# Four graph layers on one core: edge chunks padded to 128 instead of 256, and layer 2 multiplied ahead of its gathers

## The chip, the cores and the metric

One NeuronCore of one Trainium2 chip runs the whole program. The metric is the device time of one execution in microseconds (us).

## The reference, cut to what matters

3125 nodes with 256 features and 50000 edges with a weight each; the edges come sorted by `dst`. Four layers, each on `relu(layernorm(x))` and each added to `x`:

```python
h = relu(layernorm(x)); x = x + L0(h)   # segment_sum over src of ew * (h @ W)[dst], + bias
h = relu(layernorm(x)); x = x + L1(h)   # two graph convolutions without edge weights, gelu, layernorms, a skip path
h = relu(layernorm(x)); x = x + L2(h)   # gcn_conv, leaky, gcn_conv with edge weights
h = relu(layernorm(x)); x = x + L3(h)   # attention: scores per edge, softmax by src, weighted sum by dst

def gcn_conv(x, src, dst, ew, W, b):          # layer 2; layer 1 has the same form with weight 1
    h = x @ W                                 # loops (i, i) with weight 1 are added to the edges
    norm = dis[src_f] * ew_f * dis[dst_f]     # dis = 1/sqrt(sum of weights into the node)
    return segment_sum(h[src_f] * norm[:, None], dst_f) + b
```

## The kernel before

The 3125 nodes are 25 tiles of 125 rows (`TILES`, `P`), and `x` stays on the chip. In the setup the edges are sorted into slots, once by source and once by target. A **chunk** is 128 slots, one edge on each partition, and all edges of a chunk belong to one node tile. Each tile's edges are padded to whole pairs of chunks (`PAIR = 256`), which gives `CHUNKS = 440` for any input, 220 pairs, and `STEPS = 28` groups of 16 chunks. The pairs behind the last tile's edges hold padding only, whose index is row 0. Counted from the inputs, the edges fill all chunks but the last 34 of the order by source, and all but the last 30 of the order by target. Within those, half-empty pairs are padding too.

The setup computes ranks and positions, and scatters the edge records by one-hot products: `put` (L735, L737) issues 700 products (350 from each line) whose right side and result are `CHUNKS` columns wide.

The four layers read rows of neighbours from tables in HBM by **seven gather passes**, here named A to G, each over all chunks:

- A: layer 0, by source, 256 wide (`sum_over_edges`), with the aside `targets`;
- B: layer 1, by target, 257 wide, with the asides `skip_path` and `weights_d`; C: layer 1, 512 wide;
- D, E: layer 2, by target, 256 wide (`sum_projected`);
- F: layer 3, scores by source, 258 wide; G: layer 3, weighted sum by target, 515 wide.

In each pass POOL issues one indirect DMA per chunk into one of 16 buffers `G` (`gathers`, L883); a quarter of four buffers is let go when `stage` (L863) holds the next four columns of indices, which waits for the sums of four chunks, 12 behind. DVE builds a one-hot selector per chunk (`build_selector`, L895 or L897), PE multiplies it with the gathered rows into one of four PSUM banks (L949), starting at the even and stopping at the odd chunk of a pair, and DVE adds the bank to the node tile's rows (L982). Which tile, is read from memory into a register (`tile_of`, L902: a register load with some register operations and an assertion) once per pair; it stands in DVE's program ahead of the wait for the sum. In B and A further work is interleaved by hand, step by step (`beside`): the asides' one-hot rows of chunk numbers (L1349), four rows of slots (L1341), and the products of both (L1331), all `CHUNKS` wide where they count chunks.

`sum_projected` (D and E) gathers rows that are not yet multiplied with the layer's weight: PE sums each chunk transposed (two products, L1214), ACT evicts a pair's sums (L1258), PE multiplies them with the weight (two products, L1223), and DVE deposits the pair's result (L1485 in D, L1530 in E) with one tile load per pair. The nodes' own rows go the same way in small steps beside (L1231, L1238, L1263, L1267). Ahead of D stands `layer_norm("ln3")`, whose ACT row L520 writes 25 tiles that SP stores as table3. Between D and E a block applies the bias (L1503) and the bend (L1508) on DVE and the scale on ACT (L1519), and SP stores table4 (25 DMAs, L1526).

F and G select the own tile's rows of scores on PE (`expand`, L1586 and L1589, with a tile load on PE per pair), turn a 128 by 128 block (L1571), score on DVE (L1605), and in G multiply on PE (L1860) and add per pair on DVE (L1915, with DVE's own tile load per pair). F stages its index columns on ACT six chunks ahead. Between F and G a combine step works over the pairs (rows of 220, L1786 to L1832), and `project("l3h")` normalises, turns, multiplies and finishes 25 tiles (L1094, L1033, L1076, L1045, L1835).

Of the kernel before, what the change touches and what calls it, by code (L numbers as in the profile page):

```python
# [27 lines left out]
I32 = mybir.dt.int32  # L28
# [6 lines left out]
D = 256  # L35
# [9 lines left out]
PAIR = 2 * SLOTS  # L45
CHUNKS = 2 * (EDGES // PAIR + TILES)
PAIRS = CHUNKS // 2
STEPS = -(-CHUNKS // GROUP)
# [92 lines left out]
def gnn(nc, x_in, src_in, dst_in, ew_in, L0_W, L0_b, g1, be1, g2, be2, Wm1, bm1, W1, b1, W2, b2, Wm2, bm2,  # L141
        Ws, bs, L2_W1, L2_b1, L2_W2, L2_b2, L3_Ws, L3_Wt, L3_wa, L3_Wfc, L3_bfc, out):
    ctx = ExitStack()
    with ctx:
# [39 lines left out]

        dst_tile = flat[:, 7792:7792 + PAIRS]
        dst_tile_i = sb("dst_tile_i", [1, PAIRS], I32)
        src_tile_i = sb("src_tile_i", [1, PAIRS], I32)
        src_tile = sb("src_tile", [128, PAIRS])
# [80 lines left out]
        diag = aflat[0:TILES, 9100:9100 + TILES]  # L269
        atleast = aflat[0:TILES, 8800:8800 + PAIRS]  # L270
# [96 lines left out]
        def slots_by(nodes_i, name, local, tile_of_pair, tile_i, part, chunk, address=None):  # L367
# [11 lines left out]
            def count_dve(dve):  # L379
# [8 lines left out]
                for b in range(TILES):  # L388
# [3 lines left out]
                    if b:  # L392
# [5 lines left out]
                link(dve, nc.vector.tensor_scalar(bucket_c, bank[0][0:TILES, 0:1], 1.0 / PAIR,  # L398
                                                  (PAIR - 1.0) / PAIR - 0.5 + 0.5 / PAIR, ALU.mult, ALU.add))
# [4 lines left out]
                nc.vector.tensor_scalar(diag, ident[0:TILES, 0:TILES], first_c, float(PAIR), ALU.mult, ALU.mult)\  # L404
                    .then_inc(counted, 1)
                nc.vector.tensor_scalar(atleast, iota_n[0:TILES, 0:PAIRS], first_c, None, ALU.is_ge)\
# [4 lines left out]
                link(dve, nc.vector.tensor_scalar(tile_of_pair, bank[3][:, 0:PAIRS], -1.0, None, ALU.add))  # L411
                nc.vector.tensor_copy(tile_i[0:1, :], tile_of_pair[0:1, :])
# [45 lines left out]
            def on_pe(pe):  # L458
# [10 lines left out]
                nc.tensor.matmul(bank[3][:, 0:PAIRS], ones[0:TILES, :], atleast, start=True, stop=True)\  # L469
# [395 lines left out]

        def stage_on_scalar(act, index, released, before):
# [54 lines left out]
        def sum_over_edges(table, width, weight=None, by_source=False, biases=(), dest=None, aside=(), prelude=None,  # L921
                           epilogue=None):
# [9 lines left out]
            before2 = before // 2  # L932

            with nc.Block() as block:
# [36 lines left out]
                def _(dve):  # L971
# [4 lines left out]
                    def add(it, r):  # L976
                        pair = it * (GROUP // 2) + (before2 + r // 2)
# [28 lines left out]
        def project(name, src, kt, w, n, bias, finish, on_scalar, aug=None, scale=None, store=None,  # L1006
                    narrow=None, stats_of=None, touch=None, norm=None, norm_src=None, normed=False):
# [18 lines left out]
            with nc.Block() as block:  # L1026
# [87 lines left out]
                def _(dve):  # L1114
# [22 lines left out]
                    if norm is not None and not normed:  # L1137
                        norm_vector(dve, norm_src, width, seen, rooted, None, own)
# [36 lines left out]

        turned_sum = hflat[:, 0:NPS * 2 * P].rearrange("p (a b) -> p a b", a=NPS)
        evicted, pair_projected = sem("evicted"), sem("pair_projected")
        through = [0]

        def sum_projected(table, w, weight, biases, own_rows, deposit, clear=None):  # L1180

# [779 lines left out]
```

## Time and profile before

| | us |
|---|---|
| median of 3 runs | 5173.63 (5167.24 to 5174.33) |
| profiled execution, own time | 5181.72 |
| its span in the trace | 5179.9 |
| granted TensorE clock, mean of the span | 0.955 of full |

The span runs from the first to the last instruction on the core; the time of an execution holds some 2 us around it. Busy times of engines overlap, and they are shares of the whole, not of a pass. Where the trace gives instructions of a sequencer (DVEq for VectorE's, PEldq for TensorE's), these are register work and waits ahead of the engine, and are not counted as busy.

### The profile page before, as it was taken

To read this page: it belongs to the slowest core of one execution; us is meant where nothing else is said; L and a number is where in the kernel's file an instruction comes from. 1 tells how busy PE (TensorE), PEld (TensorE's weight loads), DVE (VectorE), ACT (ScalarE), POOL (GpSimd) and SP (SyncE) were. 2 spreads that over 40 slices of the span, in tenths; PEclk is the share of its full clock that TensorE was granted. 3 is DMA by queue.
4 is the path that set the end of the run, shared out by engine and by line. 5 is a ranking of instruction groups with operands and counts; after the bars stand their busy time and mean duration, and the time that the engine had idled before them with its cause. 6 is when DMAs were issued, how large, how long until landed. Compare 5 with 4: busy or idle time off the path is not lost. (4 is left out here: it accounts for less than half of the span.)

```text
span 5179.9 us, 97582 instructions
## 1 busy us (share of the span) xinstructions
PE 4382.6 (85%) x18313; PEld 2925.5 (56%) x18314; DVE 2777.5 (54%) x8188; ACT 1792.2 (35%) x6652; POOL 3259.3 (63%) x3315
## 2 busy tenths in 40 slices
PE   2999899939999888888958886788878999789996
PEld 1666555515666322222557774677746888567774
DVE  5666877737777344443334444344434555366664
ACT  5433222222332000000222222122226777567774
POOL 3883777727777357773047774677726777367774
PEclk9999999959999799999989999999999999999998
DMA  2100333353333557774023335333343333567776
GB/s 77 27 2 8 98 103 104 103 61 99 103 103 103 74 173 210 210 210 109 0 86 105 105 105 87 103 105 105 105 55 113 104 105 105 68 178 201 204 203 147
DMA packets 222430, 564.94 MB, mean 109 GB/s; under 512 B 60037, under 2 KB 90975, under 8 KB 222358
## 3 DMA queue, kind: packets, MB, share of 16 engines
q0 software_dynamic: 183200, 521.31, 40.6%
q1 hardware_dynamic: 35338, 41.38, 2.5%
q10 hardware_dynamic: 3820, 1.43, 0.1%
q8 instruction: 28, 0.46, 0.0%
q14 instruction: 44, 0.36, 0.0%
HBM read 530.23 MB, written 33.43 MB: 109 GB/s over the span
## 5 line engine op out<-in xcount | busy, mean ns | idle before, releaser
L883 POOL DMA_INDIRECT G<-table,stage x2200 | 2105.5, 957 | 1249.6 <-issue 663.6
L949 PE MATMUL bank<-G,sel 128*125 128x256 f32 (+2 forms) x2640 | 1059.3, 488 | 146.4 <-DMA G<-table,stage 98.1
L949 PEld LDWEIGHTS bank<-G,sel 128*125 128x125 f32 x2640 | 447.4, 193 | 884.7 <-issue 479.7
L1331 PE MATMUL bank<-G,acc 125*128 125x440 f32 x1600 | 727.9, 536 | 82.4 <-ACT acc L1367 82.4
L1214 PE MATMUL bank<-sel,G 128*128 128x125 f32 x3520 | 551.7, 284 | 251.0 <-DMA G<-table,stage 188.8
L1214 PEld LDWEIGHTS bank<-sel,G 128*128 128x128 f32 x3520 | 482.1, 192 | 344.1 <-issue 198.6
L883 POOL DMA_INDIRECT G<-table_src,stage x440 | 434.0, 986 | 219.9 <-issue 128.7
L1367 ACT ACTIVATE acc<-acc,G 125x128 f32<-125x128 f32 x800 | 281.8, 392 | 721.7 <-DVE acc L1341 707.0
L883 POOL DMA_INDIRECT G<-table_pt,stage x440 | 424.8, 965 | 154.9 <-issue 130.3
L982 DVE TENSOR_TENSOR acc<-bank,acc 125x257 f32 (+1 forms) x440 | 246.1, 559 | 488.9 <-PE bank L949 485.5
L1258 ACT ACTIVATE hbuf<-bank 128x250 f32<-128x250 f32 x440 | 166.7, 379 | 916.0 <-PE bank L1214 916.0
L1223 PE MATMUL bank<-l2w,hbuf 128*125 128x256 f32 x1760 | 454.3, 381 | 0.0
L1589 PE MATMUL bank<-G,ident 128*128 128x258 f32 x1320 | 398.6, 383 | 0.0
L591 POOL DMA_INDIRECT records_s<-acc x225 | 293.1, 1303 | 148.4 <-issue 148.4
L1331 PEld LDWEIGHTS bank<-G,acc 125*128 125x128 f32 x1600 | 299.2, 190 | 137.8 <-ACT acc L1367 83.8
L1349 DVE TENSOR_SCALAR G<-iota_n,G 125x440 f32<-125x440 f32 x800 | 371.8, 465 | 0.0
L1586 PE MATMUL bank<-acc 125*128 x880 | 292.4, 414 | 43.9 <-issue 15.7
L863 ACT ACTIVATE stage<-src_idx 128x4 int32 (+1 forms) x550 | 107.3, 197 | 627.9 <-PE bank L949 563.8
L1223 PEld LDWEIGHTS bank<-l2w,hbuf 128*125 128x125 f32 x1760 | 297.9, 189 | 25.2
L1586 PE MATMUL bank<-hbuf,acc 125*128 x880 | 281.6, 401 | 27.1 <-issue 18.4
L1530 DVE SCALAR_TENSOR_TENSOR x<-bank,small,x 125x256 f32 x245 | 118.5, 484 | 326.1 <-PE bank L1223 321.0
L897 DVE TENSOR_SCALAR sel<-iota_n,dst_loc,ew 128x125 f32<-128x125 f32 x880 | 270.4, 352 | 24.7 <-PEq L1490 15.1
(283 smaller groups left out, 6934.2 us busy)
## 6 DMA issues: line engine op xcount, KB each, us to landing
G<-table,stage POOLq DMA_INDIRECT x2200, 2.8
G<-table_pt,stage POOLq DMA_INDIRECT x440, 2.8
G<-table_src,stage POOLq DMA_INDIRECT x440, 3.8
table<-acc SPq DMA_DIRECT2D x25, 250.0 KB
table<-acc SPq DMA_DIRECT2D x50, 125.0 KB
records_s<-acc POOLq DMA_INDIRECT x225, 2.6
table_pt<-hbuf SPq DMA_DIRECT2D x25, 126.0 KB
table_src<-acc SPq DMA_DIRECT2D x1, 3149.4 KB
```

What stands on the lines that cost most here:

```text
L591: pool.indirect_dma_start(records_s, bass.IndirectOffsetOnAxis(ap=adr_s[:, c:c + 1], axis=0), rec_in_s[:, c, :], None).then_inc(sent[h], 16)
L883: pool.indirect_dma_start(gathered(width, r), None, table, bass.IndirectOffsetOnAxis(ap=stage[:, r:r + 1], axis=0))\
L897: return nc.vector.tensor_scalar(sel[:, r % NSEL, :], iota_n[:, 0:P], col(local, c, 1, 128), col(weight, c, 1, 128), ALU.is_equal, ALU.mult)
L949: nc.tensor.matmul(bank[q][0:P, 0:width], sel[:, r % NSEL, :], gathered(width, r), start=(r % 2 == 0), stop=(r % 2 == 1)).then_inc(summed, 1)
L982: nc.vector.tensor_tensor(row, bank[r // 2 % NPS][0:P, 0:width], row, ALU.add).then_inc(added, 1)
L1214: last = nc.tensor.matmul(bank[q][:, k * P:(k + 1) * P], gathered(D, r, 128 * k, 128 * (k + 1)), sel[:, r % NSEL, :], start=(r % 2 == 0 an ...
L1223: last = nc.tensor.matmul(bank[4 + p][0:P, 0:D], turned_sum[:, q, k * P:(k + 1) * P], w[:, k, 0:D], start=(k == 0), stop=(k == 1))
L1331: nc.tensor.matmul(bank[into][:, 0:CHUNKS], aside_part[:, r % 8, :], aside_chunk[:, r % 4, :], start=isinstance(j, int) and j == 0, stop=i ...
L1349: nc.vector.tensor_scalar(aside_chunk[:, r % 4, :], iota_n[0:P, :], col(chunk_d, j), None, ALU.is_equal)\
L1367: nc.scalar.activation(aside_part[:, r % 8, :], aside_hot[:, r % 8, :], ACT.Copy, scale=col(values, j))\
L1586: last = nc.tensor.matmul(bank[r % NPS][:, 0:WPT], turned_sel[r % NPS], at(own_rows, tile, 0, WPT), start=True, stop=not on_pe)
L1589: last = nc.tensor.matmul(bank[r % NPS][:, 0:WPT], ident[:, :], gathered(width, r, 0, WPT), start=False, stop=True)
```

## The change

Tiles are padded to single chunks of 128. There are 416 chunks (26 groups of 16) whatever the input; counted from the inputs the last 13 by source and the last 11 by target hold padding only. Register files of tiles (`dst_tile_i`, `src_tile_i`) hold an entry per chunk.

- In A, B and C each chunk has its own bank, start and stop, its own wait of PE for the add three chunks behind, its own tile load (now L910) and its own add (now L988).
- D and E use `sum_over_edges` too. `sum_projected` is gone, and with it the transposed sums, the evictions, the multiplications per pair and the clearing of D's target. The rows are multiplied ahead: `ln3` gives way to `project("l2a")`, which normalises, turns, multiplies with `l2w1` and stores; the block between D and E turns and multiplies with `l2w2` too (2 transposes, 2 products, an ACT copy and an ACT finish per tile, with DVE writing into four small buffers). Ahead of E, DVE adds the own rows for 25 tiles (`add_own_rows`), and E's adds carry a scale.
- In F the tile load on PE is per chunk, staging is eight chunks ahead instead of six, and the largest of four chunks is taken one step later, the score first.
- In G the tile loads on PE and on DVE, the bank and the add are per chunk, and the staging of indices moves from ACT to DVE.
- The combine step works on rows of 416 chunks in four parts instead of 220 pairs in two.

```diff
@@ sizes
-PAIR = 2 * SLOTS
-CHUNKS = 2 * (EDGES // PAIR + TILES)
-PAIRS = CHUNKS // 2
-STEPS = -(-CHUNKS // GROUP)
+STEPS = -(-(EDGES // SLOTS + TILES) // GROUP)
+CHUNKS = STEPS * GROUP
+PARTS = 4
+PART = CHUNKS // PARTS
...
@@ tile_of
-            return eng.value_load(col(tile_i, it * (GROUP // 2) + r // 2, 1, 1), min_val=0, max_val=TILES - 1)
+            return eng.value_load(col(tile_i, it * GROUP + r, 1, 1), min_val=0, max_val=TILES - 1)
@@ sum_over_edges
-                        q = r // 2 % NPS
                         pe.wait_ge(built, it * GROUP + (before + r + 1))
-                        if r % 2 == 0:
-                            wait_if(pe, added, it * (GROUP // 2) + (before2 + r // 2 + 1 - NPS))
+                        wait_if(pe, added, it * GROUP + (before + r + 1 - NPS))
                         pe.wait_ge(arrived[r], arrival(it, r, uses))
-                        nc.tensor.matmul(bank[q][0:P, 0:width], sel[:, r % NSEL, :], gathered(width, r),
-                                         start=(r % 2 == 0), stop=(r % 2 == 1)).then_inc(summed, 1)
+                        nc.tensor.matmul(bank[r % NPS][0:P, 0:width], sel[:, r % NSEL, :], gathered(width, r),
+                                         start=True, stop=True).then_inc(summed, 1)
...
-                        wait_if(dve, added, pair)
+                        wait_if(dve, added, it * GROUP + (before + r))
                         row = at(acc if dest is None else dest, tile, 0, width)
-                        nc.vector.tensor_tensor(row, bank[r // 2 % NPS][0:P, 0:width], row, ALU.add).then_inc(added, 1)
+                        summed_in = bank[r % NPS][0:P, 0:width]
+                        if scale is None:
+                            nc.vector.tensor_tensor(row, summed_in, row, ALU.add).then_inc(added, 1)
+                        else:
+                            nc.vector.scalar_tensor_tensor(row, summed_in, col(scale, tile), row, ALU.mult, ALU.add)\
+                                .then_inc(added, 1)
...
-                        if valid(it, r) and r % 2 == 1:
+                        if valid(it, r):
                             add(it, r)
@@ layer 2
-        layer_norm("ln3", x, acc, D, ACT.Relu, scale=dis2, store=(table3, acc, D))
-        sum_projected(table3, l2w1, ew, (l2b2_r[0:1, :],), acc,
...
+        project("l2a", x, 2, l2w1, D, None, lambda t, o: nc.vector.tensor_copy(at(acc, t, 0, D), o), on_scalar=False,
+                norm=ACT.Relu, norm_scale=dis2, store=(table3, acc, D))
+        sum_over_edges(table3, D, weight=ew, biases=(l2b2_r[0:1, :],))
...
+                for t in range(TILES):
+                    turn(t)
+                    if t:
+                        multiply(t - 1)
+                multiply(TILES - 1)
...
+                for t in range(TILES):
+                    if t + 1 < TILES:
+                        bias(t + 1)
+                    bend(t)
...
+                for t in range(TILES):
+                    copy(t)
+                    if t:
+                        finish(t - 1)
+                finish(TILES - 1)
...
-        sum_projected(table4, l2w2, ew, (), acc,
...
+        def add_own_rows(dve):
+            for t in range(TILES):
+                last = nc.vector.scalar_tensor_tensor(at(x, t, 0, D), at(acc, t, 0, D), col(dis2, t), at(x, t, 0, D),
+                                                      ALU.mult, ALU.add)
+            last.then_inc(own_added, 1)
+            dve.wait_ge(own_added, 1)
+        sum_over_edges(table4, D, weight=ew, dest=x, scale=dis2, prelude=(add_own_rows, None))
@@ layer 3, F
-        LEAD = QUARTER + 2
+        LEAD = 2 * QUARTER
...
-                        if r % 2 == 1 or r == 0:
-                            tile[0] = tile_of(pe, src_tile_i, it, r + 1)
-                        expand(pe, acc, tile[0], it, r + 1, uses1, 0, WPT, True)
+                        expand(pe, acc, tile_of(pe, src_tile_i, it, r + 1), it, r + 1, uses1, 0, WPT, True)
@@ layer 3, G
-                    if r % 2 == 0:
-                        wait_if(pe, added, it * (GROUP // 2) + (before2 + r // 2 - 1))
-                    nc.tensor.matmul(bank[6 + q][0:P, 0:D], own_sel[r % GROUP],
-                                     gathered(WSRC, r, WPT, WPT + D),
-                                     start=(r % 2 == 0), stop=(r % 2 == 1)).then_inc(summed, 1)
+                    wait_if(pe, added, it * GROUP + (before + r - 1))
+                    nc.tensor.matmul(bank[6 + r % 2][0:P, 0:D], own_sel[r % GROUP],
+                                     gathered(WSRC, r, WPT, WPT + D), start=True, stop=True).then_inc(summed, 1)
...
-                    if valid(it, r - 5) and r % 2 == 0:
+                    if valid(it, r - 5):
                         add(it, r - 5, tile_of(dve, dst_tile_i, it, r - 5))
+                    if is_ahead(it, r):
+                        stage_quarter_on_vector(dve, src_idx, it, r + LEAD, summed, before)
```

On DVE the loop of pass A shows the adds and loads; L1349 (now L1226) is the aside's row of chunk numbers, L897 (L905) the selector, L902 (L910) the tile load, L982 (L988) the add. Before:

```order
L1349 TENSOR_SCALAR G<-iota_n,G 125x440
L897 ISA
L897 TENSOR_SCALAR sel<-iota_n,src_loc,ew_s 128x125
L1349 ISA
L1349 TENSOR_SCALAR G<-iota_n,G 125x440
L897 ISA
L897 TENSOR_SCALAR sel<-iota_n,src_loc,ew_s 128x125
L902 ISA
L902 TENSOR_LOAD src_tile_i
L902 ISA x2
L982 ISA
L982 TENSOR_TENSOR x<-bank,x 125x256
```

and of the change:

```order
L1226 ISA
L1226 TENSOR_SCALAR G<-iota_n,G 125x416
L905 ISA
L905 TENSOR_SCALAR sel<-iota_n,src_loc,ew_s 128x125
L910 REGISTER_ALU
L910 TENSOR_LOAD src_tile_i
L910 ISA x2
L988 ISA
L988 TENSOR_TENSOR x<-bank,x 125x256
L1226 ISA
L1226 TENSOR_SCALAR G<-iota_n,G 125x416
L905 ISA
```

Two selectors stood to one load and one add; now every chunk has its own load group and add.

On PE the loop of pass G (L1860, now L1756, is the weighted sum; L1586 and L1589, now L1500 and L1503, select the own rows; L1571, now L1485, turns). Before:

```order
L1860 MATMUL bank<-G,acc 125x256
L1586 MATMUL bank<-hbuf,acc 128x258
L1589 MATMUL bank<-G,ident 128x258
L1570 REGISTER_ALU
L1571 MATMUL bank<-ident,acc 125x128
L1857 REGISTER_ALU
L63 REGISTER_ALU
L1860 MATMUL bank<-G,acc 125x256
L902 ISA
L902 TENSOR_LOAD dst_tile_i
L902 ISA x2
```

and of the change:

```order
L1756 MATMUL bank<-G,acc 125x256
L910 ISA
L910 TENSOR_LOAD dst_tile_i
L910 ISA x2
L1500 ISA
L1500 MATMUL bank<-hbuf,acc 128x258
L1484 REGISTER_ALU
L1485 MATMUL bank<-ident,acc 125x128
L63 REGISTER_ALU
L1756 MATMUL bank<-G,acc 125x256
```

The load group stood behind every second weighted sum; it now stands behind each.

## Rows read from the trace of the kernel before

**Rows 1.** The page of the whole execution: span, and busy time of each engine.

```profile
span 5179.9 us, 97582 instructions
PE 4382.6 (85%) x18313; PEld 2925.5 (56%) x18314; DVE 2777.5 (54%) x8188; ACT 1792.2 (35%) x6652; POOL 3259.3 (63%) x3315
```

**Rows 2.** L883 by pass, A to G: min/median/max ns, first to last start.

```profile
L883 POOL DMA_INDIRECT G<-table,stage x440: 942/946/1459, 521.5 to 1080.5; - x147
...
L883 POOL DMA_INDIRECT G<-table,stage x440: 942/946/1467, 1171.0 to 1735.0; - x147
...
L883 POOL DMA_INDIRECT G<-table,stage x440: 940/946/1006, 1846.4 to 2395.1; - x147
...
L883 POOL DMA_INDIRECT G<-table,stage x440: 940/946/999, 2642.0 to 3192.9; - x147
...
L883 POOL DMA_INDIRECT G<-table,stage x440: 942/946/1017, 3249.2 to 3798.3; - x147
...
L883 POOL DMA_INDIRECT G<-table_pt,stage x440: 940/946/2621, 3900.9 to 4478.8; - x147
...
L883 POOL DMA_INDIRECT G<-table_src,stage x440: 942/946/1409, 4549.6 to 5132.6; - x147
```

**Rows 3.** Windows of A, D, F, G: busy PE, PEld, DVE, ACT, POOL; PEclk, DMA, GB/s.

```profile
800.00:900.00 100.00, 97.88 (x315) 54.55 (x314) 79.08 (x217) 28.04 (x100) 75.93 (x80) 1.00 0.35 103
...
2800.00:2900.00 100.00, 83.76 (x513) 72.62 (x513) 40.86 (x125) 20.43 (x70) 75.63 (x81) 1.00 0.37 105
...
4000.00:4100.00 100.00, 96.74 (x475) 81.12 (x474) 54.18 (x214) 78.69 (x336) 75.95 (x80) 1.00 0.38 104
4800.00:4900.00 100.00, 96.38 (x463) 77.60 (x462) 67.84 (x250) 72.14 (x324) 75.91 (x78) 1.00 0.73 204
```

**Rows 4.** First and last sums of A and B, last adds of G.

```profile
L949 PE MATMUL bank<-G,sel x880: 377/379/762, 534.0 to 1099.7; 128*125 128x256 f32 x176
...
L949 PE MATMUL bank<-G,sel x880: 377/380/765, 1174.3 to 1753.3; 128*125 128x257 f32 x176
...
L1915 DVE TENSOR_TENSOR x<-bank,x x220: 413/424/426, 4567.4 to 5145.7; 125x256 f32 x110
```

**Rows 5.** The sums of the last chunks, in A and in E.

```profile
L949 PE MATMUL bank<-G,sel x69: 631/757/762, 1041.7 to 1099.1; 128*125 128x256 f32 x69
...
L1214 PE MATMUL bank<-sel,G x124: 274/275/346, 3764.6 to 3816.8; 128*128 128x125 f32 x124
```

**Rows 6.** Products that place the records, in the setup.

```profile
L735 PE MATMUL bank<-acc,G x350: 532/532/937, 169.4 to 514.2; 125*128 125x440 f32 x175
```

**Rows 7.** DVE's sequencer in A: two chunk rows, one tile load, next add, next row.

```profile
L1349 DVEq FUSED_REGOPS  x2: 57/57/57, 841.1 to 841.4; - x2
...
L902 DVEq FUSED_REGOPS  x2: 57/124/190, 852.5 to 852.9; - x2
L902 DVEq TENSOR_LOAD <-src_tile_i x1: 317/317/317, 852.6 to 852.6; - x1
...
L982 DVEq FUSED_REGOPS  x2: 57/57/57, 853.4 to 856.4; - x2
...
L1349 DVEq FUSED_REGOPS  x1: 57/57/57, 853.6 to 853.6; - x1
```

**Rows 8.** Tile loads on PE's sequencer in F, and idle time ahead of G's adds.

```profile
L902 PEldq TENSOR_LOAD <-src_tile_i x178: 296/303/313, 3999.7 to 4398.8; - x178
...
  issue: 31.9, 103
```

**Rows 9.** Between the passes: ln3's rows, the bias, then l3h's first and last step.

```profile
L520 ACT ACTIVATE acc<-x,small x25: 585/586/600, 2610.9 to 2622.7; - x25
...
L1503 DVE SCALAR_TENSOR_TENSOR acc<-acc,small,bank x25: 476/480/489, 3214.9 to 3231.0; 125x256 f32 x25
...
L1094 ACT ACTIVATE tile_in<-x,small x25: 585/591/600, 4505.3 to 4540.0; 125x256 f32 x20, 125x256 f32<-125x256 f32 x5
...
L1835 ACT ACTIVATE acc<-bank,small x25: 452/473/474, 4509.3 to 4542.8; 125x256 f32 x20, 125x256 f32<-125x256 f32 x5
```

More of the change, by code:

```diff
@@ L1494, in _, with turn, multiply @@
                     .then_inc(b_spread, 1)
+                def turn(t):
+                    pe.wait_ge(bent, t + 1)
+                    wait_if(pe, bent_copied, t - 1)
+                    for k in range(2):
+                        last = nc.tensor.transpose(bank[t % 2][:, k * P:(k + 1) * P], bent_in[t % 4][:, 128 * k:128 * (k + 1)],
+                                                   ident[0:P, 0:P])
+                    last.then_inc(bent_turned, 1)
+                def multiply(t):
+                    pe.wait_ge(bent_copied, t + 1)
+                    wait_if(pe, mid_done, t - 1)
+                    for k in range(2):
+                        last = nc.tensor.matmul(bank[2 + t % 2][0:P, 0:D], xt[:, t % 2, k * P:(k + 1) * P], l2w2[:, k, :],
+                                                start=(k == 0), stop=(k == 1))
+                    last.then_inc(mid_multiplied, 1)
+                for t in range(TILES):
[3 more added lines that the diff above has]
+                multiply(TILES - 1)
             @block.vector
@@ L1510, in _, with bias, bend @@
-                with dve.Fori(0, TILES // 5) as i:
-                    five(i)
+                def bias(t):
+                    wait_if(dve, bent_turned, t - 3)
+                    nc.vector.scalar_tensor_tensor(bent_in[t % 4], at(acc, t, 0, D), col(dis2, t), bank[7][0:P, 0:D],
+                                                   ALU.mult, ALU.add).then_inc(biased, 1)
+                def bend(t):
+                    dve.wait_ge(biased, t + 1)
+                    nc.vector.scalar_tensor_tensor(bent_in[t % 4], bent_in[t % 4], 0.01, bent_in[t % 4],
+                                                   ALU.mult, ALU.max).then_inc(bent, 1)
@@ L1606, in take_score, with is_ahead @@
                                            ALU.mult, accum_out=escore[:, c:c + 1]).then_inc(scored, 1)
-        def stage_ahead(act, index, it, r, released, before):
-            if r % QUARTER == 2:
-                stage_quarter(act, index, it, r + LEAD, released, before)
-        def stage_first(act, index, released, before):
-            for r in range(0, LEAD, QUARTER):
-                stage_quarter(act, index, 0, r, released, before)
-        LEAD = QUARTER + 2
+        LEAD = 2 * QUARTER
+        def is_ahead(it, r):
+            return r % QUARTER == 0 and not (isinstance(it, int) and it * GROUP + r < GROUP - LEAD)
         QUAD = 4
@@ L1656, in _ @@
             def _(pe):
-                tile = [None]
                 def turn_grid(it, r):
@@ L1676, in _ @@
                 pe.wait_ge(rows_built, 4)
[L1677 to L1680 removed]
+                for k, row in enumerate((chunk_row, last_row)):
+                    for j in range(PARTS):
+                        last = nc.tensor.transpose(bank[7][0:PART, (PARTS * k + j) * TILES:(PARTS * k + j + 1) * TILES],
+                                                   row[:, j * PART:(j + 1) * PART], ident[0:TILES, 0:TILES])
                 last.then_inc(rows_turned, 1)
@@ L1699, in exps @@
                         .then_inc(g_summed, 1)
-                stage_first(act, dst_idx, scored, 0)
+                for r in range(0, GROUP, QUARTER):
+                    stage_quarter(act, dst_idx, 0, r, scored, 0)
                 def step(it, r):
@@ L1805, in _, with turn_chunks @@
             def _(pe):
-                def turn_pairs(row):
-                    for j in range(2):
-                        last = nc.tensor.transpose(bank[4][0:half_pairs, 128 * j:128 * j + P],
-                                                   row[:, j * half_pairs:(j + 1) * half_pairs], ident[0:P, 0:P])
+                def turn_chunks(row):
+                    for j in range(PARTS):
+                        last = nc.tensor.transpose(bank[4][0:PART, 128 * j:128 * j + P],
+                                                   row[:, j * PART:(j + 1) * PART], ident[0:P, 0:P])
@@ L1810, in turn_pairs @@
                     last.then_inc(pe_done, 1)
                 def per_tile(o, a, b):
-                    for j in range(2):
-                        last = nc.tensor.matmul(o, a(j), b(j), start=(j == 0), stop=(j == 1))
-                    return last
-                pairs = lambda j: turned_pairs[:, j, :]
+                    for j in range(PARTS):
+                        last = nc.tensor.matmul(o, a(j), b(j), start=(j == 0), stop=(j == PARTS - 1))
+                    return last
+                chunks = lambda j: turned_chunks[:, j, :]
@@ L1822, in _ @@
[L1822 to L1827 removed]
+                nc.tensor.matmul(bank[7][0:P, 0:CHUNKS], top_row, chunk_row, start=True, stop=True).then_inc(pe_done, 1)
+                pe.wait_ge(step_, 5)
```

308 lines of the change are left out of this document (88 added, 220 removed).

## The prediction

> **What bounds the kernel now.** The page comes first [rows 1]: PE is busy 85% of the span and POOL 63%, but these are averages over seven gather passes and what lies between them, so the passes are read one at a time. The starts of the gathers [rows 2] show that the passes take most of the time: from first to last gather 559 us in A, 564 in B, 549 in C, 551 in D, 549 in E, 578 in F and 583 in G, together 3933 of 5180 us. The windows [rows 3] say what sets the pace. In A, D and F POOL issues 80 to 81 gathers in 100 us, 1.25 us each, 0.946 of them busy [rows 2] and the rest its own issue, at a granted clock of 1.00 (the 2.4 GHz level). PE is busy 98% in A and 84% in D and POOL's pace is the same, so POOL sets it and not PE. G manages 78. So a pass costs chunks times 1.25 us as long as no other queue needs more for a chunk, and the change takes 24 chunks from each pass.
>
> The last chunks are slower than that. In A the 69 product records between 1041.7 and 1099.1 belong to the last 34 chunks, two a chunk: 57.4 / 34 = 1.69 us each. In E 124 records, four a chunk, take 52.2 us: 1.68 to 1.70 [rows 5]. These are the chunks of padding alone, all of whose slots gather row 0. From the inputs there are 34 by source and 30 by target before, 13 and 11 after. **A pass that stays at POOL's pace** thus saves 3 × 1.25 + 21 × 1.69 = 39 us by source, and 5 × 1.25 + 19 × 1.69 = 38 us by target.
>
> **What the change adds in the passes** is a tile load, its wait and its add for every chunk. DVE's sequencer in A, where nothing is waited for [rows 7]: two chunk rows with the selector between them start at 841.1 and 841.4, 0.30 us for a chunk; a load group starts at 852.5, and its add is issued at 853.4, 0.9; the next chunk row at 853.6, 0.2. These do not overlap with one another. Before, a chunk cost 0.30 + 1.1 / 2 = 0.85 us of sequencer, well under 1.25. Now it is 0.30 + 1.1 = 1.40, and 1.41 with the rows of slots and the loop's branch: **22.6 us for 16 chunks where POOL needs 20.0**. PE's new wait for an add three chunks behind follows from that pace and adds none.
>
> Term by term, against the profiled execution (5181.7):
> - *Setup, −14.* 700 products [rows 6] of 440 columns become 416 wide. They run one behind the other; the trace has 0.37 us from start to start, and 24 / 440 of that is 0.020: 700 × 0.020.
> - *A, +14.* 23 groups in the loop at 22.6, and three written out, whose addresses need no register work, at POOL's 20: 580 us. The first sum is at 534.0, the last was at 1099.7 [rows 4], and would be at 1114.
> - *B, −11.* The same, with a selector without weight (0.03 us less a chunk): 23 × 22.1 + 60 = 568 from 1174.3, against 1753.3 [rows 4].
> - *C, −38.* No aside: 1.41 less the chunk row and the rows of slots (0.15 + 0.04) is 1.22 us for a chunk, just under 1.25. POOL's pace stays.
> - *D, −38, and E, −38.* DVE as in C. PE had four transposed products a chunk and four for a pair's weight, 513 records in 100 us [rows 3]; now it has two records a chunk. That gives nothing, since PE waited for gathers. Its share of busy time falls; in A's last chunks, at a lower clock, a record took 757 ns and the two of a chunk overlapped [rows 5], so even there they fit into 1.25. E's prelude holds DVE for 25 × 0.48 = 12 us [rows 9] (L1503 has the same form). POOL fills 16 free buffers for 20 us meanwhile: I take 0, and keep up to +10, since DVE catches up by only 0.03 us a chunk.
> - *F, −35.* PE's sequencer holds twice the tile loads, 0.30 us each with 0.3 us of register work [rows 8], beside running products: 475 records in 100 us for 80 chunks at 97% [rows 3]. Where the product queue is full, the load is covered; I take POOL's pace, less 4 us for the narrow margin. If nothing covered the 8 new groups, a group of 16 would take 20 + 8 × 0.7 = 25.6 us and F would gain nothing and lose 88.
> - *G, −17.* 16 chunks take 100 / 78 × 16 = 20.5 us now [rows 3]. DVE gets 8 more load groups and adds (8 × 1.1 = 8.8 us of sequencer), and it was idle 32% or 6.6 us of a group, 31.9 us of the pass for its own issue ahead of the adds [rows 8]. The 2.2 us over can half lie beside running instructions: 21.6. 26 × 21.6 and the 17.8 us from first gather to first add [rows 2, 4] are 579, against 596. Bounds: 20.5 kept (−45) and 22.7 (+12).
> - *Ahead of D, +10.* ln3 takes 31.1 us from its first row to D's first gather [rows 2, 9]. Its successor turns and multiplies too. The nearest row is l3h, 25 tiles from 4505.3 to 4543.3: 1.41 us a tile as its steps repeat, 35, and 6 us to the gather [rows 2, 9], so 41. From both sides: 0 if the stores cover the rest, +13 if it takes the whole 44 us of l3h.
> - *Between D and E, +9.* 34.3 us from the first bias row to E's first gather [rows 2, 9]; the new block has l3h's shape, 35 + 6, and a bias and a bend ahead of its first tile. Bounds 0 and +15.
> - *Combine, +4.* It lies in the 26.5 us from F's last gather to l3h's first step [rows 2, 9], with rows now 416 wide for 220 and four parts for two. Bounds 0 and +10.
>
> The sum is −154: 5028 on the basis of the profiled execution. That one ran 8 us above the median, so on the median's basis **5020 us**, 3% less than 5173.6.
>
> The Trainium skill speaks against the change at its main price: "DMA: Bandwidth & Descriptors", section "Latency and other measured facts", puts the floor of a tensor_load at about 600 ns. The trace has 300 to 317 ns [rows 7, 8], and it decides. By the page a chunk would cost some 0.3 us more on DVE, all passes but F would be bound by it, and the sum, an estimate from that page, would be 5028 + 6 × 416 × 0.3 − 37 (the room that C, D and E have), some 5740.
>
> **The rivals.**
> 1. *The loads hide, and POOL keeps its pace everywhere.* For it: in A DVE waits for PE before most adds, so its queue is not full today. Against it: sequencer work stood one behind the other in every row I read. Then A saves 39, B 38 and G 26 × 20 + 18 = 538 of 596, 58: 121 less than forecast, 4900.
> 2. *The sequencer is a little dearer*, 0.05 us a chunk, by the register steps of addresses that the loops now need more often. Then A, B and G lose 21 each, and C, D and E pass POOL's pace and lose 8 each: +87, 5107.
> 3. *The slow tail belongs to the end of a pass, not to its padding*, so that only 24 × 1.25 = 30 us go from C, D, E and F. Against it: A's slow stretch has the length of its padding. +33, 5053.
> 4. *Slower.* One mechanism: DVE's sequencer over all passes by target and by source, dearer by 0.10 us a chunk than worked out, because an add's wait for its sum is no longer shared by a pair, and comes after the load instead of beside it. A, B and G lose 42 each; C, D and E go to 1.32 for 1.25 and lose 29 each: +213, 5233. It decides from where the six passes eat up the gain: 6 × 416 × x less the 37 us of room that C, D and E have (3 × 416 × 0.03) is 154 at x = 0.077 us a chunk. For it: the margins in C, D and E are 0.03 us. Against it: PE can be three chunks ahead, so an add's sum is mostly there.
>
> **How the numbers follow.** A measurement of this kernel tells some 0.2%, 10 us, from no change. The forecast has 0.57 (its own range 4960 to 5080, from the bounds of G, of the blocks between the passes and ±0.02 us a chunk); rival 1 has 0.10, rival 2 0.16, rival 3 0.10, rival 4 0.07, of which a hundredth ends within 0.2%. Faster: 0.92; within 0.2%: 0.02, with a part of rival 2; slower: 0.06. The range of 8 in 10 runs from 4935, part of the way to rival 1, to 5110, which takes in rivals 2 and 3.
>
> **What would show it.** In the changed profile 416 gathers a pass; in A and B some 71 to 73 in 100 us with POOL waiting for staging, and DVE's idle time ahead of instructions put down to its own issue; in C, D, E and F 80 in 100 us; in D and E a PE busy under half; some 13 chunks at 1.7 us at the end; 38 to 44 us ahead of D and of E. It would be wrong if A ran at 80 in 100 us (rival 1), if C fell under 78 (rivals 2 and 4), or if F's PE did.

## The result and the profile after

5002.31 us, median of 4 runs (4999.52 to 5002.84), against 5173.72 (5167.24 to 5174.33): ratio 0.9671, 95% interval 0.9656 to 0.9685. The forecast was 5020 in a range of 4935 to 5110. The profiled execution of the change took 5002.66 us, 179 less than the profiled one of before (medians: 171).

The page of the changed kernel, its span, its engines and the granted clock in 40 slices:

```profile
span 5000.9 us, 95009 instructions
...
PE 4271.1 (85%) x14285; PEld 2476.0 (50%) x14286; DVE 3294.6 (66%) x9212; ACT 1575.8 (32%) x5824; POOL 3120.6 (62%) x3147
...
PEclk9999999979999999999975566555679999899998
```

PE has 4000 instructions fewer and shows 85% busy as before; its granted clock is between 0.5 and 0.7 in the slices of D and E. DVE went from 2778 to 3295 us.

The gathers (now L891) by pass, A to G: min/median/max ns, first and last start.

```profile
L891 POOL DMA_INDIRECT G<-table,stage x416: 940/949/1245, 509.4 to 1055.8; - x139
...
L891 POOL DMA_INDIRECT G<-table,stage x416: 941/947/1275, 1137.6 to 1698.9; - x139
...
L891 POOL DMA_INDIRECT G<-table,stage x416: 942/947/1007, 1800.6 to 2320.1; - x139
...
L891 POOL DMA_INDIRECT G<-table,stage x416: 942/947/1015, 2568.6 to 3088.6; - x139
...
L891 POOL DMA_INDIRECT G<-table,stage x416: 942/947/6822, 3138.4 to 3664.9; - x139
...
L891 POOL DMA_INDIRECT G<-table_pt,stage x416: 940/947/2551, 3756.3 to 4290.3; - x139
...
L891 POOL DMA_INDIRECT G<-table_src,stage x416: 940/946/1405, 4364.4 to 4954.3; - x139
```

Against [rows 2], from one pass's first gather to the next one's (the last to the end of the span), each stretch holding a pass and what follows it:

| stretch | before | after | change | forecast |
|---|---|---|---|---|
| setup | 521.5 | 509.4 | −12.1 | −14 |
| A | 649.5 | 628.2 | −21.3 | +14 |
| B | 675.4 | 663.0 | −12.4 | −11 |
| C and the block ahead of D | 795.6 | 768.0 | −27.6 | −38 + 10 |
| D and the block behind it | 607.2 | 569.8 | −37.4 | −38 + 9 |
| E | 651.7 | 617.9 | −33.8 | −38 |
| F and the combine step | 648.7 | 608.1 | −40.6 | −35 + 4 |
| G | 630.3 | 636.5 | +6.2 | −17 |

The sum is −179 for −154: two terms failed, A by 35 us and G by 23 the other way, and the rest is within 10 each, F the furthest.

Windows of A, B, D, F and G, with the columns of [rows 3]:

```profile
800.00:900.00 100.00, 92.89 (x302) 53.31 (x302) 90.69 (x247) 26.66 (x95) 73.72 (x76) 1.00 0.33 99
1500.00:1600.00 100.00, 93.60 (x318) 55.49 (x317) 86.16 (x241) 27.71 (x99) 72.28 (x73) 1.00 0.35 95
2800.00:2900.00 100.00, 92.47 (x161) 39.86 (x161) 54.41 (x159) 4.12 (x20) 75.63 (x81) 0.50 0.36 104
4000.00:4100.00 100.00, 93.05 (x471) 79.27 (x470) 60.76 (x215) 76.41 (x337) 76.13 (x79) 1.00 0.36 103
4800.00:4900.00 100.00, 93.17 (x421) 69.72 (x420) 77.47 (x282) 67.28 (x282) 67.85 (x71) 1.00 0.66 186
```

POOL issues 76 gathers in A, 73 in B and 71 in G where it had 80, 79 and 78; D keeps 81 at half the granted clock (the 1.2 GHz level), and F 79.

DVE's sequencer in A after the change, from one chunk row to the next; what would answer to [rows 7]:

```profile
L1226 DVEq FUSED_REGOPS  x2: 57/57/57, 846.5 to 847.8; - x2
...
L910 DVEq ALU_OP  x1: 40/40/40, 846.8 to 846.8; - x1
L910 DVEq TENSOR_LOAD <-src_tile_i x1: 299/299/299, 846.9 to 846.9; - x1
L910 DVEq FUSED_REGOPS  x1: 190/190/190, 847.2 to 847.2; - x1
L910 DVEq SEQ_ASSERT  x1: 23/23/23, 847.5 to 847.5; - x1
...
L988 DVEq FUSED_REGOPS  x1: 57/57/57, 847.6 to 847.6; - x1
```

From 846.5 to 847.8 is one whole chunk, 1.2 us. The load group takes from 846.8 to the add's issue at 847.6, 0.77 us, not 0.9.

B's add has one address step more ahead of its wait (L983). Counted in 16 chunks of A, then of B:

```profile
L983 DVEq ALU_OP  x3: 40/40/40, 841.1 to 860.9; - x3
...
L983 DVEq ALU_OP  x16: 40/40/40, 1550.4 to 1571.4; - x16
```

With it and the gap behind it a load group in B takes 0.85 us (1556.5 to 1557.3). C, D and E have the step too.

What POOL waited for in F, before and after:

```profile
  ACT stage L863: 24.7, 13
...
  ACT stage L863: 2.3, 4
```

In G, what POOL waited for, and the tile loads of PE's sequencer between 4600 and 5000 (there were 173 in that window before the change):

```profile
  DVE stage L871: 161.2, 98
...
L910 PEldq TENSOR_LOAD <-dst_tile_i x255: 297/302/323, 4600.1 to 4960.5; - x128
```

The blocks around D and at the start of E: l2a's norm and finish, the bias, the scale and store row of the middle block, the own rows ahead of E, and the gathers of the same microseconds:

```profile
L1104 ACT ACTIVATE tile_in<-x,small x25: 587/600/602, 2526.4 to 2557.6; 125x256 f32 x20, 125x256 f32<-125x256 f32 x5
...
L1400 DVE SCALAR_TENSOR_TENSOR tile_in<-acc,small,bank x25: 471/480/482, 3100.7 to 3126.1; 125x256 f32<-125x256 f32 x25
...
L1422 ACT ACTIVATE acc<-bank,small x25: 474/474/477, 3105.2 to 3132.2; 125x256 f32<-125x256 f32 x25
...
L1441 DVE SCALAR_TENSOR_TENSOR x<-acc,small,x x25: 475/475/485, 3137.5 to 3147.0; 125x256 f32<-125x256 f32 x25
...
L891 POOL DMA_INDIRECT G<-table,stage x5: 983/1107/6822, 3138.4 to 3149.8; - x5
```

From l2a's first norm to D's first gather it is 42.2 us, where ln3 had 31.1 [rows 2, 9]: +11.1 for a forecast of +10. The middle block took 37.7 us from its first bias row to E's first gather for 34.3: +3.4 for +9, since its tiles follow one another every 1.1 us and not 1.41. At the start of E one gather of five took 6.8 us; it ended 0.8 us behind the last addition of an own row.

### The profile page after: what moved, and what is told of

Read it like the earlier page. It is cut to its first block and busy times, and to the rows that moved or that the text cites. A ratio compares the mean times of both kernels' runs of the same rounds, so it can differ in the third digit from the quotient of the medians.

```text
span 5000.9 us, 95009 instructions
## 1 busy us (share of the span) xinstructions
PE 4271.1 (85%) x14285; PEld 2476.0 (50%) x14286; DVE 3294.6 (66%) x9212; ACT 1575.8 (32%) x5824; POOL 3120.6 (62%) x3147
## 5 line engine op out<-in xcount | busy, mean ns | idle before, releaser
L891 POOL DMA_INDIRECT G<-table,stage x2080 | 2012.4, 968 | 1204.4 <-issue 662.7
L954 PE MATMUL bank<-G,sel 128*125 128x256 f32 (+2 forms) x4160 | 1847.2, 539 | 270.4 <-DMA G<-table,stage 155.2
L954 PEld LDWEIGHTS bank<-G,sel 128*125 128x125 f32 x4160 | 826.9, 228 | 1371.6 <-issue 495.6
L988 DVE TENSOR_TENSOR acc<-bank,acc 125x257 f32 (+2 forms) x1248 | 641.0, 514 | 459.4 <-PE bank L954 323.1
L1208 PE MATMUL bank<-G,acc 125*128 125x416 f32 x1600 | 719.1, 531 | 154.6 <-ACT acc L1244 83.2
L891 POOL DMA_INDIRECT G<-table_src,stage x416 | 402.4, 967 | 261.6 <-DVE stage L871 161.2
L891 POOL DMA_INDIRECT G<-table_pt,stage x416 | 406.4, 977 | 129.3 <-issue 127.1
L1519 DVE SCALAR_TENSOR_TENSOR G<-bank,wa_b 128x258 f32<-128x258 f32 x624 | 264.0, 423 | 206.6 <-PE bank L1503 198.4
L1503 PE MATMUL bank<-G,ident 128*128 128x258 f32 x1248 | 376.4, 382 | 0.0
L1226 DVE TENSOR_SCALAR G<-iota_n,G 125x416 f32<-125x416 f32 x800 | 370.1, 463 | 0.1
L1500 PE MATMUL bank<-acc 125*128 x832 | 270.6, 407 | 41.7 <-ACT acc L1491 22.7
L1500 PE MATMUL bank<-hbuf,acc 125*128 x832 | 271.4, 408 | 38.0 <-ACT acc L1494 20.5
L905 DVE TENSOR_SCALAR sel<-iota_n,dst_loc,ew 128x125 f32<-128x125 f32 x832 | 291.9, 352 | 9.2 <-issue 8.3
L903 DVE TENSOR_SCALAR sel<-iota_n,dst_loc 128x125 f32<-128x125 f32 x832 | 245.7, 296 | 35.0 <-PEq L526 35.0
L1503 PEld LDWEIGHTS bank<-G,ident 128*128 128x128 f32 x1248 | 239.3, 192 | 35.2
L1756 PE MATMUL bank<-G,acc 128*125 128x256 f32 x832 | 253.7, 386 | 1.2 <-DVE x L1805 1.2
L1805 DVE TENSOR_TENSOR x<-bank,x 125x256 f32 x416 | 175.9, 423 | 100.2 <-PE bank L1756 60.7
```

Source lines behind the costliest of these rows:

```text
L891: pool.indirect_dma_start(gathered(width, r), None, table, bass.IndirectOffsetOnAxis(ap=stage[:, r:r + 1], axis=0))\
L905: return nc.vector.tensor_scalar(sel[:, r % NSEL, :], iota_n[:, 0:P], col(local, c, 1, 128), col(weight, c, 1, 128), ALU.is_equal, ALU.mult)
L954: nc.tensor.matmul(bank[r % NPS][0:P, 0:width], sel[:, r % NSEL, :], gathered(width, r), start=True, stop=True).then_inc(summed, 1)
L988: nc.vector.tensor_tensor(row, summed_in, row, ALU.add).then_inc(added, 1)
L1208: nc.tensor.matmul(bank[into][:, 0:CHUNKS], aside_part[:, r % 8, :], aside_chunk[:, r % 4, :], start=isinstance(j, int) and j == 0, stop=i ...
L1226: nc.vector.tensor_scalar(aside_chunk[:, r % 4, :], iota_n[0:P, :], col(chunk_d, j), None, ALU.is_equal)\
```

## The experiments

Twelve kernels. The stretches below are those of the table, read from each one's trace.

**a1: tile loads in A to E for every second chunk.** An odd chunk is added with the even one's tile, so part of the rows go to the neighbouring tile.

```diff
-                        tile = tile_of(dve, tile_i, it, r)
+                        if r % 2 == 0:
+                            kept[0] = tile_of(dve, tile_i, it, r)
+                        tile = kept[0]
```

> In passes A to E the tile load is made for every even chunk alone and its register serves the odd one too (so rows of an odd chunk can be added to the neighbouring tile); everything else is the changed kernel. Theory (the load group on DVE's sequencer is what holds A and B below POOL's pace, now 76 and 74 gathers in 100 us): A and B go back to 79 to 80, start to start A gets 20 to 30 us shorter and B 25 to 45, C, D and E stay within 3; total 4930 to 4955 from 5002. Rival (the DVE engine, 90% busy in A, or the add behind each sum sets it): A and B change by less than 8 us each; total over 4985.

4941.0 us. A is 20.0 us shorter (608.2) and B 31.0 (632.0); C, D and E are within 3. Its windows in A, B and D:

```profile
800.00:900.00 100.00, 98.52 (x319) 54.46 (x318) 94.14 (x259) 28.03 (x100) 75.94 (x80) 1.00 0.35 104
1500.00:1600.00 100.00, 97.93 (x344) 60.77 (x345) 88.78 (x260) 30.24 (x108) 76.23 (x79) 1.00 0.40 104
2800.00:2900.00 100.00, 86.72 (x161) 37.38 (x160) 54.82 (x159) 4.11 (x20) 75.63 (x81) 0.57 0.37 105
```

POOL is back at 80 and 79 while DVE is busier than before, 94%: the engine had room, its sequencer had not. There are as many adds as in the change, so it is the load group that held A and B, and not the add.

**a2, a3, a4, b2: what holds G.** Staging of indices on ACT again (a2); loads for every second chunk on DVE (a3) or on PE (a4), with rows or scores of an odd chunk taken by the even one's tile; all three (b2).

```diff
@@ a2, b2: ACT's step in G, and gone from DVE's
+                    if is_ahead(it, r):
+                        stage_quarter(act, src_idx, it, r + LEAD, summed, before)
@@ a3, b2: DVE
+                        if r % 2 == 1 or r == 0:
+                            kept[0] = tile_of(dve, dst_tile_i, it, r - 5)
+                        add(it, r - 5, kept[0])
@@ a4, b2: PE
+                        if r % 2 == 1 or r == 0:
+                            held[0] = tile_of(pe, dst_tile_i, it, r + 1)
+                        expand(pe, hbuf, held[0], it, r + 1, uses2, CHUNKS, WSRC, r % 2 == 0)
```

> Pass G's index columns are staged on ACT again, eight chunks ahead, not on DVE. G takes 636 us from its first gather to the end, 6 more than before the change, at 71 gathers in 100 us. Theory S (POOL waits for staging that stands behind DVE's other work): G gets 30 us or more shorter, total under 4972. Theory Q (staging is late only because everything is; a sequencer's work per chunk sets the pace): within 8 us, 4994 to 5010.

> In G DVE loads a tile only for every second chunk and adds both chunks with it (rows of odd chunks can go to the neighbouring tile). If DVE's sequencer sets G's pace: 1.43 us a chunk falls to 1.28 to 1.30, G 50 to 60 us shorter, total 4942 to 4955. If PE's sequencer does: under 8 us. If both are near: 15 to 30 us.

> In G PE loads a tile only for every second chunk and selects the rows of both with it (scores of odd chunks can be wrong near a tile's edge). If PE's sequencer sets G's pace: G 50 to 60 us shorter, total 4942 to 4955. If DVE's does: under 8 us. If both are near: 15 to 30 us.

> In G tile loads on PE and on DVE for every second chunk, and staging on ACT: all three of a2, a3, a4 at once, so that only the adds, banks and stops per chunk stay new (rows and scores of odd chunks can go wrong near a tile's edge). They gave 4, 4 and 22 us of G alone. If the costs lie side by side on two sequencers: more than their sum of 30, G 50 to 60 us shorter, total 4942 to 4953. If they add: 30, about 4972. If the adds and waits per chunk are the rest: G stays above 1.33 us a chunk.

G, from its first gather to the end, was 636.5 us: a2 632.5 (4993.6 in total), a3 632.6 (4995.4), a4 614.9 (4976.5), b2 583.1 (4945.6). The windows 4600 to 4700 of a3, a4 and b2:

```profile
4600.00:4700.00 100.00, 94.18 (x429) 71.20 (x428) 75.27 (x284) 67.49 (x283) 68.26 (x71) 1.00 0.68 186
```

```profile
4600.00:4700.00 100.00, 95.58 (x438) 74.18 (x438) 80.62 (x295) 69.60 (x295) 73.48 (x74) 1.00 0.70 192
```

```profile
4600.00:4700.00 100.00, 97.83 (x470) 80.89 (x468) 82.56 (x292) 76.27 (x332) 73.60 (x78) 1.00 0.73 204
```

The 161 us that POOL waited for DVE's staging cost 4 us: in a2 it waited as long for ACT's, since everything upstream was late. DVE's loads alone give 4, PE's 22, and all together 53, more than the sum of 30. Two sequencers run at nearly the same pace there, PE's the slower, and take over from each other. The staging has little part in it: c2 below keeps it on DVE and gets 52 us. With both relieved, an add and a stop for each of the 416 chunks cost nothing that is seen: 78 gathers in 100 us, the pace of before.

**b1: layer 2 ahead of its gathers, alone.** The kernel before with 440 chunks in pairs, and of the change only `project("l2a")`, the middle block, `add_own_rows` and two calls of `sum_over_edges`, whose add takes a scale.

```diff
+        project("l2a", x, 2, l2w1, D, None, lambda t, o: nc.vector.tensor_copy(at(acc, t, 0, D), o), on_scalar=False,
+                norm=ACT.Relu, norm_scale=dis2, store=(table3, acc, D))
+        sum_over_edges(table3, D, weight=ew, biases=(l2b2_r[0:1, :],))
...
+        sum_over_edges(table4, D, weight=ew, dest=x, scale=dis2, prelude=(add_own_rows, None))
```

> The kernel before with layer 2's part alone: rows multiplied ahead, D and E summed by sum_over_edges, still 440 chunks in pairs. Theory: the passes D and E stay at POOL's pace (1.25 us a gather) since PE was not what held them, and the work between the passes grows: 11 us ahead of D and 3 to 4 between D and E as in the changed kernel, and up to 7 for the own rows ahead of E, less 2 to 3 of the projection behind a pass's last sum. Total 5180 to 5197 against 5173. Rival (multiplying ahead frees PE and is part of the gain): 5165 or less.

5191.5 us, ratio 1.0041 (1.0027 to 1.0056): 0.4% slower than the kernel before, and the interval excludes no change. C's stretch with the block ahead of D grew by 10.7 us, D's by 0.9, E's by 5.3. Its gathers in D and in E:

```profile
L883 POOL DMA_INDIRECT G<-table,stage x440: 942/946/1032, 2650.5 to 3201.3; - x147
```

```profile
L883 POOL DMA_INDIRECT G<-table,stage x440: 942/946/8404, 3258.6 to 3815.6; - x147
```

D takes 550.8 us to the tenth as before [rows 2], with a third of PE's records. The whole gain of the change comes from the padding: 21 us more here, 171 less in all, so some 190 from 24 chunks fewer in seven passes, the setup's narrower tables among it. It is what was left after the added loads had taken their share.

**b3: tile loads without bounds.**

```diff
-            return eng.value_load(col(tile_i, it * GROUP + r, 1, 1), min_val=0, max_val=TILES - 1)
+            return eng.value_load(col(tile_i, it * GROUP + r, 1, 1))
```

> The changed kernel with tile_of without its bounds: the assertion and the register step ahead of it (190 and 23 ns on DVE, 151 and 18 on PE) go, but address steps that were shared appear behind the wait. If the load group costs by its steps: 0.1 to 0.2 us less a chunk in A, B and G; A and B go to 77 to 80 gathers in 100 us, total 4930 to 4975. If the compiler's steps that come in their place cost as much: within 8 us of 5002, or above it where they now stand behind the wait.

5118.8 us, 116 slower than the change: the range of the first branch is missed, and the second had "above it" without a size. Where the value's bounds aren't known at the load, the compiler asserts each address made of it, between the wait and the add. The sequencer's steps for one add in A:

```profile
L988 DVEq FUSED_REGOPS  x2: 57/124/190, 840.0 to 840.3; - x2
L988 DVEq SEQ_ASSERT  x2: 23/23/23, 840.2 to 840.4; - x2
```

A grew by 22.6 us, B by 29.1, C by 14.1, G by 3, and E by 54.4, whose add has the scale's address too; its gathers went to 1.39 us each:

```profile
L891 POOL DMA_INDIRECT G<-table,stage x416: 940/946/6820, 3203.4 to 3775.8; - x139
```

D stayed where it was (569.1). So E has little room: a chunk took 1.18 us of DVE's sequencer there (read at 3400), and with two more register steps and two more assertions it takes 1.35. Rival 4 supposed a dearer sequencer too, by another cause (the wait) and in all of these passes; here G and D hardly moved.

**b4: the own rows between D and E.** Each add four tiles behind its finish, in the middle block.

```diff
+                def own(t):
+                    dve.wait_ge(mid_done, t + 1)
+                    nc.vector.scalar_tensor_tensor(at(x, t, 0, D), at(acc, t, 0, D), col(dis2, t), at(x, t, 0, D),
+                                                   ALU.mult, ALU.add)
...
-        sum_over_edges(table4, D, weight=ew, dest=x, scale=dis2, prelude=(add_own_rows, None))
+        sum_over_edges(table4, D, weight=ew, dest=x, scale=dis2)
```

> The 25 own-row adds of layer 2, which hold DVE for 10 us at the start of E, are made between D and E, each four tiles behind its finish. If they cost E what it is longer than D (526.5 against 520.0 us from first to last gather): 4 to 7 us, total 4995 to 4998. Rival: DVE becomes the slowest engine of the block between (0.9 + 0.48 us a tile against 1.28 now) and gives back 2 to 5 of it: 4999 to 5003.

4993.9 us (4991.1 to 4995.8), 8 less and 1 under the expected range; 6.4 of them are in E's stretch. Its gathers in E:

```profile
L891 POOL DMA_INDIRECT G<-table,stage x416: 942/946/1012, 3139.4 to 3659.1; - x139
```

The longest gather is 1.0 us and not 6.8, and the pass 519.7 us and not 526.5. The middle block did not slow: 49.8 us from D's last gather to E's first in both.

**c1, c2, c3: the loads made cheap, with all of the computation.** c1 tells the bounds and leaves the assertion out; c2 fills four registers with one load, in all passes, on DVE and PE; c3 is c2 with a2 and b4.

```diff
@@ c1
+            return nc.values_load(col(tile_i, it * GROUP + r, 1, 1), engines=[eng.engine], min_val=0,
+                                  max_val=TILES - 1, skip_runtime_bounds_check_because="tiles are counted to 24")
@@ c2, c3 (and for PE's expand in F and G, and DVE's add in G)
+                        if r % 4 == 0:
+                            kept[0] = tiles_of(dve, tile_i, it, r, 4)
+                        tile = kept[0][r % 4]
```

> The changed kernel with a tile load that has its bounds told and not asserted: the register step and the assertion behind each load go (190 and 23 ns on DVE, 151 and 18 on PE, about 0.28 and 0.25 us with what lies between), and nothing comes in their place. If the load group's steps are what holds A, B and G: A and B go to POOL's pace (79 to 80 in 100 us; 18 to 22 us and 28 to 40 shorter), G to 1.30 to 1.36 us a chunk (25 to 50 shorter), total 4895 to 4930. If the memory read of 0.30 us itself is the cost and the rest is hidden: 4985 or more.

> One unasserted load instruction fills four registers, in A to G on DVE and PE: a quarter of the loads. Everything the changed kernel computes is computed. If loads on the two sequencers are the whole loss: A 20 and B 31 shorter as with a1, G 53 as with b2, total 4885 to 4902. If the adds per chunk are still a limit in G: 4905 to 4925.

> c2 with G's staging on ACT and the own rows added between D and E (b4 gave 8 us of the total). If the parts add: 8 us under c2, and 0 to 4 more from staging: 4873 to 4894.

c1: 4911.6 us; A 18.9 shorter than in the change, B 21.4 (28 to 40 was expected), G 41.8. c2: 4897.6; A 20.1, B 31.1, G 52.3. c3: 4888.8 (4887.1 to 4891.3), ratio to the kernel before 0.9454 (0.9441 to 0.9467), faster than both kernels. One load of four in c2, and its windows in A, B and G:

```profile
L915 DVEq TENSOR_LOAD <-src_tile_i x80: 339/344/352, 600.5 to 999.6; - x80
```

```profile
800.00:900.00 100.00, 98.47 (x318) 53.98 (x317) 94.01 (x258) 27.02 (x97) 75.93 (x80) 1.00 0.35 104
1500.00:1600.00 100.00, 97.96 (x343) 60.11 (x342) 89.58 (x260) 30.87 (x110) 76.14 (x78) 1.00 0.39 103
4600.00:4700.00 100.00, 97.89 (x472) 81.77 (x471) 82.79 (x314) 73.55 (x312) 76.06 (x79) 1.00 0.73 207
```

Four registers cost 0.344 us where one cost 0.30, and c2 gives back what the change had lost to its loads, in each of the three stretches to about 1 us of a1 and b2.

**c4: 16 more chunks of padding in every pass.**

```diff
-STEPS = -(-(EDGES // SLOTS + TILES) // GROUP)
+STEPS = -(-(EDGES // SLOTS + TILES) // GROUP) + 1
```

> The changed kernel with one more group of 16 chunks of padding alone in every pass (432 chunks). If padding chunks are slow in themselves (all slots gather row 0: 1.69 us each in the kernel before): the passes C, D, E and F get 27 us longer each. If only the end of a pass is slow, whatever is in it: 20 us each (16 at 1.25).

5191.0 us, 189 more than with 416 chunks; 7.6 of it lie in the setup, 27.1 in A, 27.3 in B and 23.0 in G. The stretches of C, D, E and F grew by 24.8, 24.2, 26.2 and 28.4 us, 25.9 on the mean, nearer the 27 of slow padding than the 20. In the changed kernel the last 11 chunks of D, two records each, take 17.7 us, 1.6 each:

```profile
L954 PE MATMUL bank<-G,sel x22: 631/696/762, 3080.2 to 3097.9; 128*125 128x256 f32 x22
```

So a chunk whose slots all gather one row is slower, wherever the pass ends. It is not TensorE's clock: these are E's pass before the change and its padding, then D's padding after it, with the columns of [rows 3]:

```profile
3700.00:3750.00 50.00, 42.77 (x265) 37.47 (x265) 21.59 (x63) 10.50 (x37) 37.82 (x41) 1.00 0.37 105
3764.00:3817.00 53.00, 33.96 (x185) 25.17 (x186) 13.57 (x39) 6.15 (x20) 26.53 (x28) 1.00 0.84 75
...
3079.00:3097.00 18.00, 12.31 (x22) 4.94 (x20) 6.14 (x17) 0.00 (x0) 8.10 (x9) 0.50 0.88 75
```

At a granted clock of 1.00 as at 0.50 the DMA engines are busy 84 and 88% with 75 GB/s, where the chunks before took 37% for 105. The transfers themselves take longer: a packet of 4 KB took 0.16 us at the median in the middle of D and E, and 0.6 to 0.8 in their last ten chunks. Why, was not tried. Of the 38 us that a pass at POOL's pace saves, this is 8: 24 chunks at 1.25 us would be 30.

## Why the prediction held, and where it did not

It named the cause of nearly every stretch: chunks counted by POOL's pace, padding at 1.69 us, a tile load per chunk that DVE's sequencer pays for in A and B, PE's products in layer 2 worth nothing, and two blocks that get longer. B, C, the setup and the block ahead of D came out within 2 us, B by luck. The total is 18 us under the forecast: A, F and the middle block came out cheaper, and G, which came out dearer, hid part of it.

- **A, +14 forecast, −21 measured.** The failed step is "a load group starts at 852.5, and its add is issued at 853.4, 0.9". That group stood first behind the loop's branch, where further register steps for addresses come; the usual one in A takes 0.77. A chunk costs 1.22 us of sequencer in the rows above, and the looped groups run at 1.33 a chunk, not 1.41: from sum to sum the 23 groups took 488 us for my 520. The three groups written out took 56 for my 60. a1 and c2 show the kind of cost to be right (20 us) and its size too large (the forecast had 53 against POOL's pace).
- **B came out right, by luck**: 1.39 us a chunk in its looped groups for my 1.38, and its loads cost 31 us (a1) where I had 27. The row behind the branch in A holds an address step ahead of the wait (L979, now L983) that 13 of 16 chunks of A don't have and all 16 of B do. At 0.085 us each that is 1.1, and A's groups take 21.2 us where B's take 22.2. So the row that I read in A fitted B and not A.
- **G, −17 forecast, +6 measured.** The failed step is that the term counted DVE alone. "21.6" for 16 chunks became 22.8, 1.42 a chunk. PE's sequencer got eight more load groups for 16 chunks too, which I had weighed for F, found covered, and not carried to G, where PE's sequencer issues the weighted sums and their waits as well. The pace ended above the dearest that I had allowed (22.7). a4 against a3 (22 us against 4) shows PE's to be the slower one, b2 that both bind.
- **D with the block behind it, −29 forecast, −37 measured.** The pass was near, −41 to the first bias row for −38; the middle block's tiles were sized after l3h (1.41 us) and are quicker (1.1).
- **E, −38 forecast, −34 measured,** inside the bound I kept for the own rows ("I take 0, and keep up to +10"), but not by the mechanism named. I looked at DVE arriving late; what happened is that the third gather lasted 6.8 us, until those adds were done (b4 gave 6.4 back).
- **F with the combine step, −31 forecast, −41 measured.** I had put nothing for the staging, which is now eight chunks ahead instead of six: POOL's waits for it fell from 24.7 us to 2.3, and the first 32 gathers took 43 us where they had taken 51. No run changed F's staging by itself, so this is likely and not shown.

Of the rivals, 1 (loads hide) is refuted by a1: they cost 20 and 31 us. Rival 2 did not come as a time: A was cheaper and B as forecast. Rival 3 (the tail belongs to the end) is refuted by c4 and by the DMA shares beside it. Rival 4, slower, did not come. b3 made the sequencer dearer by other steps and lost 116 us, so E's margin is real; D kept its pace.

One sign that I gave was wrong: PE was to be busy under half in D and E, and shows 92% at a granted clock of 0.50. The products were two thirds fewer and each took longer.

The floor of about 600 ns for a tensor_load in the Trainium skill ("DMA: Bandwidth & Descriptors", section "Latency and other measured facts") did not apply: 296 to 323 ns in the rows here, and 344 for four registers at once.

## What to carry to other kernels

A tile number read into a register costs not its 0.3 us of memory read but the whole group of register steps and the assertion ahead of the next wait, 0.77 to 0.85 us of DVE's sequencer here, which none of the sequencer's other steps overlapped. It costs time only where that sequencer sets the pace, as in A and B and not in C and D. Count it on every engine that does it, per iteration, and load several at once. When a part of a change takes work from an engine that waits anyway, time that part alone: here it cost 21 us, and the rest of the change brought 190. Take durations of sequencer groups from the middle of a loop body, not from behind its branch.

## What the runs showed of the hardware

- At the start of E DVE makes 25 adds with both tensors in SBUF (`x` and `acc`, L1441, 3137.5 to 3147.4), and POOL's gathers were held meanwhile: the first took 1.1 us, the second 1.3, and the third 6.8, to 0.8 us behind the last add; nearly all others of the pass took 0.95. In b1 the second gather took 8.4. At the start of D an addition of 6.8 us whose second input is a PSUM bank let gathers of 0.94 to 0.95 us through. The Trainium skill ("SBUF — State Buffer", section "Who interferes with whom") says that a DVE instruction with two SBUF inputs contends with a GpSimd instruction that reads SBUF, through a read interface that both share, and that one with at most one SBUF input, outside the perf modes that use both ports, does not. A gather reads its indices from `stage` in SBUF, and the traces agree; b4, which moved the adds, took the longest gather back to 1.0 us. The section also infers for `tensor_tensor` that it doesn't hold up the writing of descriptors; here `scalar_tensor_tensor` held a gather for 6.8 us, and the measurement decides. Why two gathers got through between the adds and the third did not, no run shows.
- In D and E the granted clock fell to between 0.50 (the 1.2 GHz level) and 0.69 in windows of 100 us, where PE made some 160 products in 100 us instead of 513, and POOL's 80 to 81 gathers in 100 us stayed. PE shows 92% busy there without being a limit.
- Gathers of one row by all 128 slots came through every 1.6 to 1.7 us, with the DMA engines 84 to 88% busy. Those of different rows kept POOL's pace of 1.25, with the DMA engines 37% busy.
